# Bf16 rests of queries and keys formed by matmuls in PSUM instead of by VectorE

### What is the reference?

```python
h = layernorm(x) * (1 + cb) + sb
for e in range(4):                       # four tiles of 128 tokens
    xn = layernorm(h[tile e], norm_w, norm_b)
    m = 128 // 2 ** e                    # features that tile e uses
    q[tile e] = xn[:, :m] @ q_w[:, :m].T + q_b      # k and v likewise
attn = softmax(q @ k.T * 128 ** -0.5)    # 8 heads of 16 features
out[tile e] = (attn @ v)[tile e, :m] @ o_w[:m, :m].T + o_b[:m]
x = x + gb * out
```

### Which lines change?

TensorE subtracts each bf16 part from the sum in PSUM, by a matmul of minus the identity with that part. ScalarE copies all three parts straight out of PSUM. The scale moves from the first copy into the exponential. For tiles 1 to 3 a matmul of zeros opens the accumulation. The value projection waits for the third part (before, for the first rest). The lags are new.

```diff
-    project_v=(21, 19, 20, 22),
+    less_first=(19, 17, 19, 20),
+    less_second=(20, 18, 20, 21),
+    project_v=(22, 19, 21, 22),
     split0=(17, 17, 19, 22),
+    split1=(20, 18, 20, 23),
+    split2=(21, 19, 21, 24),
     take_v=(23, 21, 24, 32),
-    rest1=(19, 18, 19, 21),
-    split1=(20, 19, 21, 28),
-    rest2=(21, 18, 19, 22),
-    split2=(24, 22, 28, 21),
...
# TensorE
+                        pe.matmul(qk_bank, zerosb[0:1, 0:P], zerosb[0:1].rearrange("p (z n) -> p z n", z=2), start=True, stop=False)
                         for z in range(2):
-                            m = pe.matmul(..., start=True, stop=True)
+                            m = pe.matmul(..., start=False, stop=z == 1)
...
+                def less(t, r):
+                    pe.wait_ge(s(f"split{r}"), t + 1)
+                    pe.matmul(qk_bank, minusb[:], parts5[:, t, r], start=False, stop=True, skip_group_check=True).then_inc(s("rest_made"), 1)
...
                 def project_v(t):
-                    pe.wait_ge(s("rest1_ready"), t + 1)
+                    pe.wait_ge(s("split2"), t + 1)
...
# ScalarE
                 def split0(t):
                     act.wait_ge(s("qk_made"), t + 1)
-                    act.activation(parts5[:, t, 0], qk_bank, ACT.Copy, scale=QK_SCALE).then_inc(s("split0"), 1)
+                    act.activation(parts5[:, t, 0], qk_bank, ACT.Copy).then_inc(s("split0"), 1)
 
                 def split1(t):
-                    act.wait_ge(s("rest1_ready"), t + 1)
-                    act.activation(parts5[:, t, 1], pair(qk_rest, t), ACT.Copy).then_inc(s("split1"), 1)
+                    act.wait_ge(s("rest_made"), 2 * t + 1)
+                    act.activation(parts5[:, t, 1], qk_bank, ACT.Copy).then_inc(s("split1"), 1)
+
+                def split2(t):
+                    act.wait_ge(s("rest_made"), 2 * t + 2)
+                    act.activation(parts5[:, t, 2], qk_bank, ACT.Copy).then_inc(s("split2"), 1)
...
-                            act.activation(pT3[:, kt, c_0:c_1], bank[b][:, 0:c_1 - c_0], ACT.Exp).then_inc(s("exp_ready"), 1)
+                            act.activation(pT3[:, kt, c_0:c_1], bank[b][:, 0:c_1 - c_0], ACT.Exp, scale=SCORE_SCALE).then_inc(s("exp_ready"), 1)
...
# GpSimd
+                pool.memset(zerosb[:], 0.0)
+                pool.tensor_scalar(minusb[:], ident, -1.0, None, ALU.mult).then_inc(s("minusb_ready"), 1)
...
# VectorE
-                def rest1(t):
-                    dve.wait_ge(s("split0"), t + 1)
-                    dve.scalar_tensor_tensor(pair(qk_rest, t), qk_bank, QK_SCALE, parts5[:, t, 0], ALU.mult, ALU.subtract).then_inc(s("rest1_ready"), 1)
-
-                def rest2(t):
-                    dve.wait_ge(s("split1"), t + 1)
-                    dve.wait_ge(s("rest1_ready"), t + 1)
-                    dve.tensor_tensor(parts5[:, t, 2], pair(qk_rest, t), parts5[:, t, 1], ALU.subtract).then_inc(s("split2"), 1)
```

More of the change, by code:

```diff
@@ L229, in build @@
         modR, gsign, gabs, woG, woG2 = sb("modR", 4 * D), sb("gsign", 2 * D), sb("gabs", 2 * D), sb("woG", D), sb("woG2", 4 * D)
-        identb = sb("identb", P, BF16)
+        identb, minusb = sb("identb", P, BF16), sb("minusb", P, BF16)
+        zerosb = sb("zerosb", 2 * P, BF16)
         narrow = sb("narrow", 3 * D)
@@ L234, in build @@
         h2a, h2, base, outb, xnT = bC, sb("h2", T), sb("base", T), xh, sb("xnT", T)
-        qk_rest = sb("qk_rest", 2 * T)
-        pair = lambda t_, t: t_[:, 2 * P * t:2 * P * t + 2 * P].rearrange("p (z n) -> p z n", z=2)
         qk_bank = bank[4][:, P:3 * P].rearrange("p (z n) -> p z n", z=2)
-        QK_SCALE = float(D) ** -0.25
+        SCORE_SCALE = float(D) ** -0.5
         parts = sb("parts", NT * 3 * 2 * P, BF16)
@@ L635, in project @@
                         pe.wait_ge(s("narrow_loaded"), 16)
+                        pe.matmul(qk_bank, zerosb[0:1, 0:P], zerosb[0:1].rearrange("p (z n) -> p z n", z=2), start=True, stop=False)
                         for z in range(2):
-                            m = pe.matmul(bank[4][:, P * (z + 1):P * (z + 2)], w_narrow[0:NARROW, z, :], tile(xnT, t)[0:NARROW], start=True, stop=True)
+                            m = pe.matmul(bank[4][:, P * (z + 1):P * (z + 2)], w_narrow[0:NARROW, z, :], tile(xnT, t)[0:NARROW], start=False, stop=z == 1)
                     else:
@@ L642, in project, with less_first, less_second @@
                     m.then_inc(s("qk_made"), 1)
+                def less(t, r):
+                    pe.wait_ge(s(f"split{r}"), t + 1)
+                    pe.matmul(qk_bank, minusb[:], parts5[:, t, r], start=False, stop=True, skip_group_check=True).then_inc(s("rest_made"), 1)
+                def less_first(t):
+                    if t == 0:
+                        pe.wait_ge(s("minusb_ready"), 1)
+                    less(t, 0)
+                def less_second(t):
+                    less(t, 1)
                 def project_v(t):
-                    pe.wait_ge(s("rest1_ready"), t + 1)
+                    pe.wait_ge(s("split2"), t + 1)
                     if t:
@@ L704, in _ @@
                 pe.wait_ge(s("attn_ready"), 1)
-                stages = dict(hidden=hidden, logits=logits, project_out=project_out, turn=turn, project=project, project_v=project_v,
+                stages = dict(hidden=hidden, logits=logits, project_out=project_out, turn=turn, project=project,
+                              less_first=less_first, less_second=less_second, project_v=project_v,
                               stack=of_last(stack), stack_early=of_early(stack))
@@ L953, in _ @@
                 stages = dict(gelu=gelu, gate_exp=gate_exp, square_mixed=square_mixed, mixed_rms=mixed_rms, second_rstd=second_rstd, third_rstd=third_rstd,
-                              scale_normed=scale_normed, split0=split0, take_v=take_v, split1=split1, take_stack=of_last(take_stack), take_stack_early=of_early(take_stack))
+                              scale_normed=scale_normed, split0=split0, split1=split1, split2=split2, take_v=take_v, take_stack=of_last(take_stack), take_stack_early=of_early(take_stack))
                 take_wu(0)
@@ L1361, in _ @@
                               second_norm_end=second_norm_end, third_stats=third_stats, third_norm=third_norm,
-                              rest1=rest1, rest2=rest2, take_stack=of_last(take_stack), take_stack_early=of_early(take_stack))
+                              take_stack=of_last(take_stack), take_stack_early=of_early(take_stack))
                 for step in range(STEPS):
```

### What does the profiler show before the change?

The page is one execution under the profiler, slowest core; times in us unless marked ns, Lnnn a source line. Parts: engine busy times, 40 slices in busy tenths (PEclk is TensorE's granted clock), DMA queues, the critical chain, the costliest instruction groups (busy, mean ns, idle before and its releaser), DMA issues.

```text
span 135.1 us, 4147 instructions; the slowest of 8 cores (131.9 to 135.1 us)
## 1 busy us (share of the span) xinstructions
PE 97.9 (72%) x1720; PEld 71.3 (53%) x1720; DVE 86.3 (64%) x304; ACT 56.9 (42%) x135; POOL 43.7 (32%) x78
## 2 busy tenths in 40 slices
PE   6849999993352757473595898554459786999993
PEld 6739664572351646452463586343348464636772
DVE  0360499999999553248959667875769997511222
ACT  3071411692002344251573295375332532489540
POOL 4017030007999988999900000000002800000000
PEclk9986999999855555555555555555555999599999
DMA  3999999439000000000000011342400000000011
GB/s 92 180 211 272 228 210 262 106 47 221 17 5 5 0 5 7 0 7 5 0 0 7 0 39 42 91 105 50 106 10 0 2 5 0 0 0 5 0 39 39
DMA packets 11842, 8.16 MB, mean 60 GB/s; under 512 B 8432, under 2 KB 10960, under 8 KB 11600
## 3 DMA queue, kind: packets, MB, share of 16 engines
q1 hardware_dynamic: 11536, 7.48, 24.1%
q10 hardware_dynamic: 288, 0.43, 1.2%
HBM read 6.60 MB, written 1.34 MB: 59 GB/s over the span
## 4 chain that ended last, share of the span: by engine, by line
DVE 41%; PE 40%; issue 7%; ACT 5%; DMA 5%; SPq 0%; DVEq 0%
DMA first<-in_first 5%; DVE mx_tile L1348 3%; PE psum L597 3%; PE psum L670 3%; PE psum L744 3%; PE psum L468 3%; PE psum L498 3%; PE psum L607 3%; PE psum L572 3%; PE psum L554 2%; PE psum L749 2%; DVE prod L1276 2%; PE psum L581 2%; PE psum L776 2%; PE psum L759 2%
## 5 line engine op out<-in xcount | busy, mean ns | idle before, releaser
L1097 POOL TENSOR_TENSOR base<-h,fourth 128x512 f32<-128x512 f32 x1 | 1.3, 1266 | 36.3 <-DVE h L1315 36.3
L468 PE MATMUL psum<-constants 128*128 128x128 f32 x66 | 12.1, 360 | 1.1 <-POOL constants L1015 1.1
L468 PEld LDWEIGHTS psum<-constants 128*128 128x128 f32 x66 | 11.5, 270 | 1.6 <-POOL constants L1015 1.1
L1348 DVE TENSOR_REDUCE mx_tile<-psum 128x2 f32<-128x512 f32 (+4 forms) x16 | 9.9, 648 | 0.9 <-PE psum L694 0.7
L997 ACT ACTIVATE shared<-psum 128x512 f32<-128x512 f32 (+1 forms) x16 | 8.2, 572 | 3.7 <-PE psum L744 3.5
L541 PE MATMUL psum<-shared 96*32 96x16 f32 x256 | 3.6, 212 | 7.8 <-issue 4.2
L694 PE MATMUL psum<-early 96*128 96x128 bf16 (+3 forms) x41 | 6.3, 271 | 3.3 <-DVE mx_tile L1348 2.1
L358 ACT ACT_TABLE_LOAD x6 | 7.7, 1283 | 1.7 <-PEq L1523 1.7
L572 PE MATMUL psum<-S,WU 32*32 32x32 f32 x120 | 5.0, 246 | 3.8 <-DVE S L1224 3.5
L541 PEld LDWEIGHTS psum<-shared 96*32 96x32 f32 x256 | 3.3, 139 | 8.2 <-issue 8.2
L581 PE MATMUL psum<-uC,kC 32*32 32x32 f32 x120 | 5.0, 244 | 3.5 <-DVE uC L1216 3.3
(11 more groups left out here) (245 smaller groups left out, 281.1 us busy)
## 6 DMA issues: line engine op xcount, KB each, us to landing
shared<-in_toep SPq DMA_DIRECT2D x1, 1536.0 KB, 16.4
fourth<-in_fourth SPq DMA_DIRECT2D x1, 1098.0 KB, 18.9
early<-in_taps SPq DMA_DIRECT2D x3, 256.0 KB, 7.6
shared<-v_padded SPq DMA_DIRECT2D x1, 768.0 KB, 5.1
third<-in_third SPq DMA_DIRECT2D x1, 711.5 KB, 12.9
early<-qk_slots SPq DMA_DIRECT2D x3, 192.0 KB, 3.2
qk_slots<-parts SPq DMA_DIRECT2D x4, 96.0 KB, 1.9
second<-in_second ACTq DMA_DIRECT2D x1, 289.0 KB, 6.6
```

The costliest lines, as they stand in the source:

```text
L468: pe.matmul(bank[to][:, 3 * P:], constants[:, 0:P], constants[:, 0:P], start=True, stop=True)
L1348: dve.tensor_reduce(mx3[:, t - 1, ns[0]:ns[-1] + 1], bank[MAX_BANKS[i]][:, 0:keys * len(ns)].rearrange("p (m k) -> p m k", k=keys), AX, AL ...
```

### How long did it take before?

| | before |
|---|---|
| measured time, median of 3 | 136.6 us |
| the profiled execution's own time | 136.92 us |
| its span (slowest core; all cores 131.9 to 135.1) | 135.1 us |
| TensorE busy | 97.9 us (72%) |
| VectorE busy | 86.3 us (64%) |
| ScalarE busy | 56.9 us (42%) |
| GpSimd busy | 43.7 us (32%) |
| chain that ended last: VectorE / TensorE / ScalarE | 41% / 40% / 5% of the span |

### Faster or slower?

Run time went up by 3.1%.

The changed kernel takes 141.85 us (median of 5 runs, 141.18 to 142.14), against 136.69 us before. The ratio is 1.031, with a 95% interval of 1.025 to 1.037: 3.4 to 5.1 us slower. Beside other kernels it was measured once more later, at 1.025 (1.012 to 1.038). The profiled execution took 141.18 us with a span of 139.4 us on its slowest core.

What follows compares the result with a forecast made beforehand. No engine was taken as full; a chain of waits between in-order TensorE, ScalarE and VectorE bounds the kernel. 136.6 + 3.1 (late logits) - 0.4 (given back) = 139.3 us; forecast 139.2 us, range 137.7 to 140.3.

Steps and rivals of the forecast that it cites:

- The sum to the logits: Tile 1's copies and value projection ahead of tile 3's logits: logits end at 95.8 us against 92.66, 3.1 us late.
- The delay is carried: VectorE's in-order list: tile 3's late logits transposition precedes tile 2's normalization and tile 3's mixing, carrying 3.1 us to the end.
- given back 0.4 us: Tiles 2 and 3: VectorE is freed of 1.6 us of rests, but TensorE waits for copies, so only 0.4 us counted.
- the sum: Whole kernel: 136.6 + 3.1 late logits - 0.4 given back = 139.3 us.
- The rival named for the other side: Score maxima: VectorE catches up without eight rests (3.3 us), about 1 us net, 135.6 us; chance of faster 0.09.

### Why the prediction had the direction and the mechanism right and the size too small

**The main cause.** In the changed kernel TensorE's in-order queue has the value projection of tile 1 ahead of the gate logits of tile 3. That projection waits for the third ScalarE copy of tile 1, which is queued behind the gelu's two function table loads of 1.28 us each. The logits are transposed 2.8 us late, counted from the first key activation (81.7 us against 78.9, medians of eight cores), and the delay goes to the end. With ScalarE held up by unused copies in the unchanged kernel, so that these logits came 2.6 us late and nothing else was altered, it took 1.027 times its time (1.019 to 1.035), against 1.031 and, measured again, 1.025 of the change. (The last link differs there: the transposition of the logits waits in VectorE's queue for a rest of tile 1, and that for a copy behind the second table load.) With tile 1's second rest, its second and third copy and its value projection moved behind tile 3's gelu or logits, and the rests still formed on TensorE, the changed kernel took 1.011 times (0.996 to 1.026).

**The sum to the logits was nearly right.** It was forecast link by link (output projection, first rest, copy, table load, gelu, table load, copy, values, logits) and came to 3.1 us late; 2.8 us was measured (2.4 us on core 3 in absolute times). The trace has these links in this order. As written down, the terms add up to 95.7 us and not 95.8, so 3.0 us late, and the total of 139.3 us stands as 139.2 in the forecast. A subtraction took 0.39 us by its modelled ends, not at most 0.3, but the copy behind the first one began 0.24 us after the output projection ended, for which 0.25 had been counted. The gap is mostly the gelu, whose two parts took 0.62 us here instead of the 0.80 us read before (there they also waited for the second half of their input), and the value projection, which overlaps the logits behind it (it starts at 93.53 us, they at 94.12 us). The Trainium skill, "ScalarE: Activation LUTs", section "What ACT_TABLE_LOAD costs", gives about 1283 ns for a load, which these traces show, and a drain of about 1380 ns with it, which they don't: the gelu starts 0.02 us behind the load's end (89.86 + 1.28 = 91.14, then 91.16 us).

**"The delay is carried" held.** The prediction said that VectorE's list has the late transposition ahead of tile 2's normalization and tile 3's mixing. At the last mixed tile the changed kernel is 2.8 us late, and at the first matmul with which TensorE stacks the parts of tiles 2 and 3 it is 2.5 us late. With the delay alone it is 2.6 us at the logits and still 2.6 us at that stacking.

**The step that failed: "given back 0.4 us", and nothing lost behind it.** The sum had no term for TensorE's clock. Up to the first stacking matmul 0.3 us came back. Behind it, in the mean of the eight cores, the stacking (from its first to its last matmul) took 11.4 us instead of 10.2, and the stretch from there to the last exponential 15.1 us instead of 15.7. So the last exponential is 3.0 us late: 0.5 us more was lost, where the sum counted nothing. In this part of the kernel TensorE's clock is first at half (1.2 GHz), rises to full (2.4 GHz) somewhere between 101 and 113 us, and in many cores falls once more for some microseconds; the page before has the full clock from 104 us on, which is true of its core 3 only up to 114 us. Before the change half clock hit the stacking (a late rise or a fall) in 4 of 8 cores, after it in 7 and, measured again, in 6 of 8. In the three kernels with the rests on VectorE (24 cores) the stacking takes 9.0 to 9.5 us without half clock and 10.7 to 11.7 us (median 11.0) with it. In the five traces with the rests on TensorE (40 cores) it takes 9.1 to 9.7 us without and 11.6 to 12.1 us (median 11.7) with it. By the medians half clock costs 2.4 us instead of 1.7 us there. That the subtractions and the late value projection are the reason, as they put more of that stretch on TensorE, was not isolated. Where the fall came behind the stacking instead, as in four cores before the change, the stretch behind it took 16.3 to 16.4 us instead of 14.9 to 15.3.

At full clock from the rise to the end, nothing is lost behind the logits beyond the sum. One core in each of the two traces of the changed kernel is like that, with the last exponential at 115.2 and 115.0 us. No core of the kernel before is; with the logits' places moved there, at no change in its time (ratio 0.999), one core is, at 113.0 us. That is 2.1 us apart, where the sum had 2.7.

**How much of the excess is chance.** The time is that of the slowest of eight cores, and over the forecast 2.5 us (139.2 less 136.7) the first measurement has 0.9 to 2.6 us more. The slowest cores of the two traces are 4.3 us apart (139.4 against 135.1 us). Of this, 0.8 us lies ahead of the first key activation (14.8 against 14.0 us), ahead of every stage that the change moves, and 3.5 us behind it, against 3.0 us in the mean of the cores. The second measurement, 1.025, would be 140.1 us on the time of before and lies within the forecast range of 137.7 to 140.3 us. So the forecast missed the first measurement partly by the missing term and partly by which cores the clock happened to slow.

**What stays open.** Whether the change makes half clock on the stacking more frequent isn't settled. It came in 13 of 16 cores of the changed kernel, but in 11 of 24 with the same new work and tile 1's stages or tile 3's logits moved, and in 13 of 24 with the rests on VectorE; with the delay alone it was 5 of 8. The places of the stages may matter, or chance. The Trainium skill, "TensorE: Matmul & The Clock Gate", Part 1, says that the array runs at 1.2 or 2.4 GHz and that the same kernel can change over at different points from run to run; the cores of one execution differ in this way here, with rises from about 101 to 111 us before the change. Whether the new work costs anything in better places is open too. With tile 1's stages moved the mean span of a core was 0.8 us over before, with a ratio whose interval includes 1; measured again, its median was 140.8 us, beside 138.4 us of before and 137.9 us of the kernel with the rests on VectorE and the same places. The last exponential shows no such cost in the mean of the cores (114.1 and 114.7 us against 114.4 us).

**The rival named for the other side did not come.** It was that VectorE would catch up later without its eight rests, for 135.6 us. VectorE does reach the last norm of tile 3 sooner: 1.8 us behind the first stacking matmul instead of 2.8 us. But TensorE turns that tile only behind the stacking of tile 2. On cores with full clock from the rise to the end, in the kernels with tile 1's stages moved, the last exponential is 112.9 to 113.3 us after the first key activation with the rests on TensorE (seven cores of two traces), and 113.0 us with them on VectorE (one core).

### What carries over to other kernels?

When work moves to another engine in a software pipeline, the question is which stage stands behind the new wait in each in-order queue. Here a copy of 0.4 us sat behind two table loads and held back another tile's critical stage by 2.8 us, while 1.7 us of VectorE work saved showed no gain. Write the chain through all queues link by link, then ask what clock the work behind it will run at, and for a metric that is the slowest of many cores, what the unluckiest core will meet.

Test a suspected delay by putting it into the old kernel alone. Here that gave 1.027 of its time, against 1.031 and 1.025 of the change, with none of the new instructions. And take away the delay from the new kernel too: here 1.011 was left, with an interval (0.996 to 1.026) too wide to say whether the new work itself costs something.

### What did the runs show of the hardware that was not expected?

- The granted clock of cores running the same program in one execution differs by place and length. Before the change, core 6 rose only at about 111 us and core 1 at about 101 us. After the rise four cores kept full clock for 10 us and three for 3 to 4 us, and the half clock then lasted 3 to 7 us.
- A fall is also seen near 8 to 12 us, where four of eight cores before the change dropped to half for about 3 us and did their first key activation at 13.1 to 14.0 us, against 10.5 to 10.9 us on the others. That is nearly as large as the whole effect studied, and it is why stages are counted from that point.
- A fall of the clock costs more or less by where it lands. Before, on cores 0, 1, 3 and 5, it came at 111 to 118 us, behind the stacking, around filler matmuls whose results nothing uses; there it cost about 1.3 us (16.3 to 16.4 us from the last stacking matmul to the last exponential, instead of 14.9 to 15.3). On the stacking it cost 1.7 us, and 2.4 us with the rests on TensorE.
